# An expert layer in slot tiles: rows fetched two tiles ahead of the weights, a shared product in two parts, an eviction on another engine

## The chip, the cores and the metric

The kernel runs on one core of one Trainium2 chip. The time is the device time of one execution in microseconds (us); lower is better. Times of several executions are given by their median, and beside them stands one execution that the hardware profiler recorded, from which every row below is taken. TensorE is called PE in the rows (PEld is its weight load), VectorE is DVE, ScalarE is ACT, GpSimd is POOL, SyncE is SP. SPq and ACTq are the instructions with which SP and ACT issue DMAs.

## What is computed

The reference is four layers over 16 x 64 tokens of width 512, each added to its input after a layer norm: a cross attention, a small mixture of low-rank adapters, a second cross attention, and a mixture of experts with a shared expert. The change touches only the last one:

```python
gu_s = x2 @ shared_w_gate_up.T                 # shared expert, 2 x 512 wide
g_s, u_s = jnp.split(gu_s, 2, axis=-1)
shared_out = jax.nn.silu(g_s) * u_s @ shared_w_down.T
probs = jax.nn.softmax(x2 @ gate_w.T, axis=-1) # 16 experts
topk_vals, topk_idx = jax.lax.top_k(probs, 2)
...
gu = jnp.einsum('th,eih->eti', x2, w_gate_up)  # experts, 2 x 128 wide
g, u = jnp.split(gu, 2, axis=-1)
out_e = jnp.einsum('eti,ehi->eth', jax.nn.silu(g) * u, w_down)
return jnp.einsum('eth,te->th', out_e, combine) + shared_out
```

## The kernel before

The 1024 tokens lie in 8 tiles of 128 rows (PAIRS). For the experts each token is written twice, once for each of its two experts, into a list `xs` in DRAM by an indirect DMA on POOL (L542). The list is cut into 31 slot tiles of 128 rows (SLOT_TILES), each of which belongs to one expert; its number is read at run time from `tile_expert`. The result of a slot tile goes to a list `ys` in DRAM, from which POOL gathers the rows again at the end (L566), and DVE adds them to X (L1131, `add_routed`).

The products of the gate and up weights are made in split precision: each operand is split into a high and a low part, and three matmuls (L1258 to L1260, the helper `three`) stand for one. For slot tile s the work is:

- SP fetches the 128 rows from `xs` into `slot_rows_in` (L397, tile name CTX) and the down weights of the expert into one of four buffers (L400; their tile names are lora_in, lora_out, w1k and w1v). Both have four buffers (RAW = 4).
- PE turns the rows (four transposes, L1592, `turn_slots`). ACT writes the high part SXh (L758), DVE the low part SXl (L1196).
- The gate and up weights of all experts lie in SBUF (GU). ACT writes their high part Wh (L754, `gu_high`), POOL their low part Wl (L551, `split_gu`, with a tiny instruction L550 in front). Both have two buffers, so tile s + 2 takes over the buffer of tile s: `gu_high` of s + 2 waits until the products of s are done.
- PE makes the 12 products of gate and up (L1258 to L1260). ACT takes the tanh of the gate half (L780, tile name Vs), DVE makes the activated values in two steps (L1215, L1219), PE transposes them (L1618), ACT evicts this (AT, L785), PE multiplies by the down weights (L1627), ACT evicts the product into Yst (L770, tile name CTX, `result`), and ACT issues the store into `ys` (L763).

Every engine runs its own program of steps s = 0 to 34 in order (`slot_step`, the middle part as a hardware loop over four steps), and semaphores join them. At step s PE turns the rows of tile s + 1, makes the gate and up products of tile s, transposes the activated values of tile s - 1 and makes the down product of tile s - 2. At step s ACT does SXh of s + 1, the tanh of s, AT of s - 1, the eviction of s - 3, Wh of s + 2 and the store of s - 4, in this order. DVE does SXl of s + 1 and the two activation steps of s. On SP `fetch(s)` issues the rows of tile s once the rows of tile s - 4 have been turned, and then waits for the down product of tile s - 4 before it issues the down weights of tile s.

After the 31 slot tiles come the last two of the four chunks of the shared expert. Their gate and up weights are loaded by SP into the buffers of the slot rows (`late_gu`, L391), split by ACT and POOL as tiles 31 and 32, and multiplied by `gate_up(1, q)` on all tokens; q counts chunk and token half. `gate_up(1, 0)` stands in PE's step 31, ahead of the last transpose and the down products of tiles 29 and 30. Their down weights are split by two pairs of DVE instructions (`split_down`, L1204 and L1206) in DVE's steps 31 and 32.

Of the kernel before, what the change touches and what calls it, by code (L numbers as in the profile page):

```python
# [41 lines left out]
TOP_K = 2  # L42
# [9 lines left out]
def build(nc, io):  # L52
    with ExitStack() as ctx:
# [219 lines left out]
        def raw_dn(r):  # L273
            return raw_down[r]

        def slot_rows(list_, k):

            return list_[ds(k, 1)].rearrange("o p n -> (o p) n")
# [55 lines left out]
        @block.sync  # L334
        def _(sp):
            sp.dma_start(CTX[:, 0:1, :], ctx_rows[:, 0:1]).then_inc(ld_ctx[0], 16)
            for c in range(4):
                sp.dma_start(X[:, 2 * c:2 * c + 2, :], x_rows[:, 2 * c:2 * c + 2]).then_inc(ld_x[c], 16)
            sp.wait_ge(ld_wqk, 8 * 16)
            sp.wait_ge(ld_wv, 4 * 16)  # L340
            sp.dma_start(CTX[:, 1:, :], ctx_rows[:, 1:]).then_inc(ld_ctx[1], 16)
            sp.dma_start(lora_in[:, :, 0:P], io["lora_a"]).then_inc(ld_wb, 16)
            sp.dma_start(lora_in[:, :, P:P + LORAS], io["lora_r"]).then_inc(ld_wb, 16)
            sp.dma_start(lora_out[:, :], io["lora_b"]).then_inc(ld_wb, 16)
            sp.dma_start(br[:, :], io["br"].partition_broadcast(P)).then_inc(ld_wb, 16)
            sp.dma_start(w1q[:, :, :, :], io["w1q"]).then_inc(ld_wc, 16)
            sp.dma_start(w1k[:, :, :], io["w1k"]).then_inc(ld_wc, 16)
            sp.dma_start(w1v[:, :, :], io["w1v"]).then_inc(ld_wc, 16)
            sp.dma_start(w1o[:, :, :], io["w1o"]).then_inc(ld_wc, 16)
            sp.dma_start(gate_t[:, :, :], io["gate"]).then_inc(ld_wc, 16)  # L350
            for v in range(2):
                sp.dma_start(Wraw[:, v, :], io["w_all"][EXPERTS + v]).then_inc(ld_w[v], 16)

            sp.wait_ge(a_kps, PAIRS)
            sp.dma_start(CTXT[:, :, :], io["ctx_t"]).then_inc(ld_ctxt, 16)

            sp.wait_ge(zeroed, ZEROED)
            for r in range(FILLS):
                sp.dma_start(xs_fill[:, r], zeros[:, :].unsqueeze(1).broadcast_to([P, FILL, D])).then_inc(xs_filled, 16)

            def load_gu(first, last):
                for e in range(first, last):
                    sp.dma_start(GU[:, e, :], io["w_all"][e][:, 0:W_GU]).then_inc(ld_gu, 16)

            sp.wait_ge(c_wl, 1)
            load_gu(14, 16)
            sp.wait_ge(c_qps, PAIRS)
            load_gu(12, 14)
            sp.wait_ge(c_pt, UNITS * PAIRS)
            load_gu(0, 4)  # L370
            sp.wait_ge(c_pv, UNITS * PAIRS)
            load_gu(4, 8)
            sp.wait_ge(g_l, PAIRS)
            sp.wait_ge(g_cp, PAIRS)
            sp.wait_ge(g_lps, PAIRS)
            load_gu(8, 12)

            sp.wait_ge(g_chain, WEIGHED + ROUTE_STEPS)
            sp.wait_ge(d_wl, 2)

            def fetch(base, s):

                n, r = counter(base), s % RAW
                if s < SLOT_TILES:
                    e = sp.value_load(tile_expert[0:1, ds(n(s), 1)], min_val=0, max_val=EXPERTS - 1)
                    w = io["w_all"][ds(e, 1)].rearrange("o p n -> (o p) n")
                else:
                    w = io["w_all"][EXPERTS + 2 + s - SLOT_TILES]
                    sp.wait_ge(r_xt, s - 1)
                    c = s - SLOT_TILES  # L390
                    sp.dma_start(late_gu[c], w[:, 0:W_GU]).then_inc(ld_late[c], 16)  # L391
                if s < SLOT_TILES:
                    if s >= RAW:
                        sp.wait_ge(r_xt, n(s - RAW + 1))
                    if s == 0:
                        sp.wait_ge(dispatched, 16 * TOP_K * PAIRS)
                    sp.dma_start(slot_rows_in[:, r, :], slot_rows(io["xs"], n(s))).then_inc(ld_slots[r], 16)  # L397
                if s >= RAW:
                    sp.wait_ge(r_down, n(s - RAW + 1))
                sp.dma_start(raw_dn(r), w[:, W_GU:W_COLS]).then_inc(ld_dn[r], 16)  # L400

            for s in range(HEAD):
                fetch(None, s)
            with sp.Fori(0, LAPS) as i:
                for s in range(HEAD, HEAD + RAW):
                    fetch(i, s)
            for s in range(HEAD + RAW * LAPS, WEIGHTS):
                fetch(None, s)
            for t in range(PAIRS):
                sp.wait_ge(d_sum, t + 1)  # L410
                sp.dma_start(out_rows[:, t, :], X[:, t, :]).then_inc(d_out, 16)
            sp.wait_ge(d_out, 16 * PAIRS)
# [157 lines left out]
        def _(act):  # L570
# [191 lines left out]
                act.wait_ge(r_y, n(s + 1))  # L762
                act.dma_start(slot_rows(io["ys"], n(s)), Yst[:, r, :]).then_inc(st_y[r], 16)  # L763

            def result(base, s):
                n, r = counter(base), s % RAW
                act.wait_ge(r_down, n(s + 1))
                if s >= RAW:
                    act.wait_ge(st_y[r], laps(base, s - RAW))
                act.activation(Yst[:, r, :], bank(6 + s % 2), ACT.Copy).then_inc(r_y, 1)  # L770

            def slot_step(base, s):
                n, v = counter(base), s % 2
                if s + 2 < WEIGHTS:
                    w_gu = raw_gu(act, base, s + 2)
                if s + 1 < SLOT_TILES:
                    slots_high(base, s + 1)
                if s < SLOT_TILES:
                    act.wait_ge(r_gu, n(s + 1))
                    act.activation(TH[:, v, :], bank(v)[:, 0:INTER], ACT.Tanh, scale=0.5).then_inc(r_th, 1)  # L780
                if 1 <= s <= SLOT_TILES:
                    act.wait_ge(r_tr, n(s))
                    if s >= 3:
                        act.wait_ge(r_down, n(s - 2))
                    act.activation(AT[:, 1 - v, :], bank(3 - v)[:, 0:P], ACT.Copy).then_inc(r_at, 1)  # L785
                if 3 <= s < SLOT_TILES + 3:
                    result(base, s - 3)
                if s + 2 < WEIGHTS:
                    gu_high(base, s + 2, w_gu)
                if s >= 4:  # L790
                    store(base, s - 4)
# [16 lines left out]
        def _(dve):  # L808
# [390 lines left out]
            def split_down(c):  # L1199
# [5 lines left out]
                dve.wait_ge(r_whd, c + 1)  # L1205
                dve.tensor_tensor(Wl[:, v, w], raw_dn(s % RAW), Wh[:, v, w].bitcast(F32), op=ALU.subtract).then_inc(r_wld, 1)  # L1206

            def slot_step(base, s):
                n, v = counter(base), s % 2
                if s + 1 < SLOT_TILES:  # L1210
                    slots_low(base, s + 1)
                if s < SLOT_TILES:
                    g, up = bank(v)[:, 0:INTER], bank(v)[:, INTER:2 * INTER]
                    dve.wait_ge(r_th, n(s + 1))
                    dve.scalar_tensor_tensor(A1[:, v, :], TH[:, v, :], 1.0, g, ALU.add, ALU.mult).then_inc(r_a1, 1)  # L1215
                    dve.wait_ge(r_a1, n(s + 1))
                    if s >= 2:
                        dve.wait_ge(r_tr, n(s - 1))
                    dve.tensor_tensor(A2[:, v, :], up, A1[:, v, :], op=ALU.mult).then_inc(r_act, 1)  # L1219
                elif s < WEIGHTS:  # L1220
                    split_down(s - SLOT_TILES)
# [30 lines left out]
        def _(pe):  # L1252
# [282 lines left out]
                pe.matmul(bank(5)[:, 0:EXPERTS], all_ones[:, :], picked_sum[:, :], start=True, stop=True).then_inc(g_rank, 1)  # L1535


            def gate_up(k, q):
                v = (q + k) % 2
                if k:  # L1540
                    pe.wait_ge(r_wlg, SLOT_TILES + q % 2 + 1)
# [2 lines left out]
                if q >= 2:  # L1544
                    pe.wait_ge(d_act, SHARED_UNITS * k + q - 1)
                tokens = slice(HALF_TILES * (q // 2), HALF_TILES * (q // 2 + 1))
                for part, done in enumerate((d_g, d_u)):
                    out = bank(2 * part + v).rearrange("p (a n) -> p a n", a=HALF_TILES)
                    for h in range(HC):
                        w = slice((2 * h + part) * INTER, (2 * h + part + 1) * INTER)  # L1550
                        last = three(out, Wh[:, v, w], Wl[:, v, w], XNTh[:, tokens, h, :], XNTl[:, tokens, h, :], h == 0,
                                     h == HC - 1)
                    last.then_inc(done, 1)

            def down(k, q):
                v = (q + k) % 2
# [39 lines left out]
            def slot_step(base, s):  # L1596
# [1 line left out]
                if s + 1 < SLOT_TILES:  # L1598
                    turn_slots(base, s + 1)
                if s == SLOT_TILES:  # L1600
                    pe.wait_ge(r_at, SLOT_TILES - 1)
                    pe.wait_ge(r_act, SLOT_TILES - 1)
                    gate_up(1, 0)
                if s < SLOT_TILES:
                    pe.wait_ge(r_wlg, n(s + 1))
                    pe.wait_ge(r_xl, n(s + 1))
# [22 lines left out]
            turn_slots(None, 0)  # L1629
            run_slots(pe, slot_step)  # L1630
            pe.wait_ge(r_at, SLOT_TILES)
            gate_up(1, 1)
            pe.wait_ge(r_y, SLOT_TILES)
            down(1, 0)
# [49 lines left out]
```

## Time and profile before

| | us |
|---|---|
| median of 3 runs | 560.73 (560.37 to 564.98) |
| the profiled execution | 557.39 |
| its span, from the first to the last instruction | 555.7 |
| mean granted clock of TensorE | 0.966 of full speed |
| busy: PE, PEld, DVE, ACT, POOL | 471.4, 360.9, 341.7, 251.6, 260.1 |

The busy times are those of the whole span, in which several layers with different limits follow one another; a matmul that is recorded as busy is not one at its peak, as matmuls overlap. The slot tiles run from about 388 us to 506 us of the span, and the last shared products from there to the end.

### The profile page before, as it was taken

What the parts mean: (1) busy time and instruction counts of PE and PEld (TensorE: products, weight loads), DVE (VectorE), ACT (ScalarE), POOL (GpSimd) and SP (SyncE); (2) the same over time, 40 slices, a digit from 0 to 9 for tenths busy, and PEclk for the clock granted to TensorE, in tenths of its full rate; (3) what the DMA queues carried; (4) which work ended last, traced back from release to release, by engine and by line L of the source; (5) the groups of instructions that cost most, each with busy time, mean ns of one, the idle gap of its engine ahead of it and who ended that gap; (6) DMA issues with size and microseconds to landing.
All of it is one profiled execution on the core that took longest, in us unless ns stands there. A gap on an engine that the chain in (4) does not pass through costs nothing.

```text
span 555.7 us, 10609 instructions
## 1 busy us (share of the span) xinstructions
PE 471.4 (85%) x3463; PEld 360.9 (65%) x3463; DVE 341.7 (61%) x684; ACT 251.6 (45%) x539; POOL 260.1 (47%) x261
## 2 busy tenths in 40 slices
PE   0688999999978789999999958999777788888993
PEld 0456666666746578888888638878655556655772
DVE  4667767677586567787777957555432333335277
ACT  0465565665634344454344305203466676662310
POOL 3455554645571463123331206258567667664460
PEclk9799999999999999999999986799999999998997
DMA  6920000004950020000000170425566676774573
GB/s 191 367 97 2 1 0 0 1 1 155 405 199 0 1 77 2 1 0 0 0 0 16 61 302 2 151 112 192 173 189 218 201 214 213 215 219 158 171 224 135
DMA packets 29919, 64.80 MB, mean 117 GB/s; under 512 B 4672, under 2 KB 5184, under 8 KB 29504
## 3 DMA queue, kind: packets, MB, share of 16 engines
q1 hardware_dynamic: 21824, 47.77, 25.4%
q0 software_dynamic: 2560, 8.39, 4.6%
q10 hardware_dynamic: 5504, 8.23, 4.2%
q8 instruction: 18, 0.29, 0.2%
q14 instruction: 13, 0.11, 0.1%
HBM read 41.58 MB, written 22.81 MB: 116 GB/s over the span
## 4 chain that ended last, share of the span: by engine, by line
PE 47%; issue 15%; POOL 11%; DVE 9%; DMA 9%; ACT 4%; SPq 3%; POOLq 1%; DVEq 0%; ACTq 0%
PE banks L1258 7%; DMA CTX<-xs 7%; PE banks L1259 6%; PE banks L1260 6%; PE banks L1412 5%; POOL GU L475 4%; PE banks L1469 3%; POOL xs L542 3%; POOL GU L473 3%; PE banks L1627 3%; PE banks L1455 2%; PE banks L1592 2%; PE banks L1296 2%; PE banks L1308 1%; DMA X<-in_x 1%
## 5 line engine op out<-in xcount | busy, mean ns | idle before, releaser
L551 POOL TENSOR_TENSOR Wl<-GU,Wh 128x1024 fp32r<-128x1024 f32 x31 | 73.4, 2368 | 0.1
L601 ACT ACTIVATE GU<-banks,neg_max 128x512 f32<-128x512 f32 x64 | 43.4, 683 | 41.2 <-DVE neg_max L887 41.2
L473 POOL TENSOR_TENSOR GU<-GU,rsums 128x512 f32<-128x512 f32 x32 | 34.8, 1089 | 57.3 <-DVE rsums L892 57.3
L1196 DVE TENSOR_TENSOR SXl<-banks,SXh 128x512 fp32r<-128x512 f32 x31 | 21.4, 692 | 59.2 <-ACT SXh L758 59.2
L1258 PE MATMUL banks<-Wh,SXh 128*128 128x256 f32 (+1 forms) x156 | 51.1, 327 | 7.8 <-DVE SXl L1148 6.1
L512 POOL TENSOR_TENSOR XNTh<-KTh,block_mask 128x512 fp32r<-128x512 f32 x16 | 16.7, 1043 | 80.8 <-DVE KTl L980 80.8
L887 DVE TENSOR_REDUCE neg_max<-banks 128x1 f32<-128x512 f32 x64 | 41.0, 684 | 13.8 <-PE banks L1296 13.8
L1308 PE MATMUL banks<-ident,GU 128*128 128x128 f32 x256 | 39.3, 286 | 11.1 <-POOL GU L473 5.9
L1260 PE MATMUL banks<-Wh,SXl 128*128 128x256 f32 (+1 forms) x156 | 48.2, 309 | 0.0
L1259 PE MATMUL banks<-Wl,SXh 128*128 128x256 f32 (+1 forms) x156 | 48.1, 308 | 0.0
L689 ACT ACTIVATE GU<-banks 128x512 f32<-128x512 f32 x32 | 19.1, 596 | 55.2 <-PE banks L1455 55.2
L1308 PEld LDWEIGHTS banks<-ident,GU 128*128 128x128 f32 x256 | 28.0, 143 | 23.3 <-POOL GU L475 9.5
L1592 PEld LDWEIGHTS banks<-ident,CTX 128*128 128x128 f32 x124 | 13.3, 140 | 43.4 <-DMA CTX<-xs 38.2
L1592 PE MATMUL banks<-ident,CTX 128*128 128x128 f32 x124 | 20.0, 284 | 21.6 <-DMA CTX<-xs 21.4
L1258 PEld LDWEIGHTS banks<-Wh,SXh 128*128 128x128 f32 x156 | 29.9, 192 | 11.2 <-DVE SXl L1148 7.0
L1322 PE MATMUL banks<-GU,Vs 128*64 128x128 f32 x512 | 34.8, 279 | 0.0
L475 POOL TENSOR_TENSOR GU<-GU,rsums 128x512 f32<-128x512 f32 x32 | 33.4, 1044 | 0.0
L754 ACT ACTIVATE Wh<-GU 128x1024 fp32r x31 | 33.0, 1064 | 0.6 <-issue 0.6
L1033 DVE RECIPROCAL crec<-banks 128x128 f32<-128x128 f32 x32 | 30.4, 949 | 3.6 <-PE banks L1469 3.6
L1322 PEld LDWEIGHTS banks<-GU,Vs 128*64 128x64 f32 x512 | 27.3, 136 | 7.8 <-issue 7.0
L1260 PEld LDWEIGHTS banks<-Wh,SXl 128*128 128x128 f32 x156 | 29.9, 192 | 1.7
L1259 PEld LDWEIGHTS banks<-Wl,SXh 128*128 128x128 f32 x156 | 30.0, 192 | 1.5
(213 smaller groups left out, 1228.0 us busy)
## 6 DMA issues: line engine op xcount, KB each, us to landing
xs<-zeros SPq DMA_DIRECT2D x8, 1024.0 KB, 13.9
GU<-in_w_all SPq DMA_DIRECT2D x16, 512.0 KB, 5.2
CTX<-xs SPq DMA_DIRECT2D x31, 256.0 KB, 2.8
ys<-CTX ACTq DMA_DIRECT2D x31, 256.0 KB, 2.0
lora_in<-in_w_all SPq DMA_DIRECT2D x9, 256.0 KB, 2.7
X<-in_x SPq DMA_DIRECT2D x4, 512.0 KB, 5.9
CTX<-in_ctx_t SPq DMA_DIRECT2D x1, 2048.0 KB, 8.4
lora_out<-in_w_all SPq DMA_DIRECT2D x8, 256.0 KB, 2.7
```

Source lines behind the costliest of these rows:

```text
L473: gp.tensor_tensor(p_rows(n, 0), p_rows(n, 0), rsums[:, 2 * n:2 * n + 1].broadcast_to([P, D]), op=ALU.mult).then_inc(a_norm, 1)
L475: gp.tensor_tensor(p_rows(n, 1), p_rows(n, 1), rsums[:, 2 * n + 1:2 * n + 2].broadcast_to([P, D]), op=ALU.mult).then_inc(a_norm, 1)
L551: gp.tensor_tensor(Wl[:, v, 0:W_GU], w_gu, Wh[:, v, 0:W_GU].bitcast(F32), op=ALU.subtract).then_inc(r_wlg, 1)
L601: act.activation(p_rows(n, b), bank(s_bank), ACT.Exp, bias=neg_max[:, s_bank:s_bank + 1], accum_out=sums[:, 2 * n + b:2 * n + b + 1]).then ...
L754: act.activation(Wh[:, v, 0:W_GU], w_gu, ACT.Copy).then_inc(r_whg, 1)
L887: dve.tensor_reduce(neg_max[:, s_bank:s_bank + 1], bank(s_bank), AX.X, ALU.max, negate=True).then_inc(a_max, 1)
L1258: pe.matmul(out, lhs_h, rhs_h, start=first, stop=False)
L1259: pe.matmul(out, lhs_h, rhs_l, start=False, stop=False)
L1260: return pe.matmul(out, lhs_l, rhs_h, start=False, stop=final)
L1308: last = pe.transpose(bank(4 + b)[:, sc * P:(sc + 1) * P], p_rows(n, b)[:, sc * P:(sc + 1) * P], ident[:, :])
L1322: last = pe.matmul(bank(PV)[half[b], n * P:(n + 1) * P], Vs[:, p % 2, sc, half[b]], PT[:, n % 2, b, sc * P:(sc + 1) * P], start=(sc == 0), ...
L1592: last = pe.transpose(bank(4 + v)[:, h * P:(h + 1) * P], slot_rows_in[:, r, h * P:(h + 1) * P], ident[:, :])
```

## The change

Three things change. On SP the rows of slot tile s are now followed by the down weights of tile s - 2 in place of those of tile s; each of the two keeps its own wait. The late gate and up weights of the shared expert keep their wait and their place in the order of the rows, so that they too now come ahead of the down weights of tiles 29 and 30. On PE `gate_up` takes the parts to make (gate is 0, up is 1): `gate_up(1, 0)` makes its gate part in step 31 as before and its up part after the last down product; the wait for the evicted transposes in front of the gate part is gone. The eviction of the down product moves from ACT's step, between AT and Wh, to the start of DVE's step, as a `tensor_copy`.

```diff
-            def fetch(base, s):
+            def fetch_rows(base, s):
+                n, r = counter(base), s % RAW
+                if s >= RAW:
+                    sp.wait_ge(r_xt, n(s - RAW + 1))
+                if s == 0:
+                    sp.wait_ge(dispatched, 16 * TOP_K * PAIRS)
+                sp.dma_start(slot_rows_in[:, r, :], slot_rows(io["xs"], n(s))).then_inc(ld_slots[r], 16)
+
+            def fetch_down(base, s):
                 n, r = counter(base), s % RAW
...
                 if s >= RAW:
                     sp.wait_ge(r_down, n(s - RAW + 1))
                 sp.dma_start(raw_dn(r), w[:, W_GU:W_COLS]).then_inc(ld_dn[r], 16)
+
+            def fetch(base, s):
+                if s < SLOT_TILES:
+                    fetch_rows(base, s)
+                elif s < WEIGHTS:
+                    c = s - SLOT_TILES
+                    sp.wait_ge(r_xt, s - 1)
+                    sp.dma_start(late_gu[c], io["w_all"][EXPERTS + 2 + c][:, 0:W_GU]).then_inc(ld_late[c], 16)
+                if s >= 2:
+                    fetch_down(base, s - 2)
...
-            for s in range(HEAD + RAW * LAPS, WEIGHTS):
+            for s in range(HEAD + RAW * LAPS, WEIGHTS + 2):
                 fetch(None, s)
```

```diff
             def slot_step(base, s):          # ACT
...
-                if 3 <= s < SLOT_TILES + 3:
-                    result(base, s - 3)
...
+            def result(base, s):             # DVE
+                n, r = counter(base), s % RAW
+                dve.wait_ge(r_down, n(s + 1))
+                if s >= RAW:
+                    dve.wait_ge(st_y[r], laps(base, s - RAW))
+                dve.tensor_copy(Yst[:, r, :], bank(6 + s % 2)).then_inc(r_y, 1)
+
             def slot_step(base, s):
                 n, v = counter(base), s % 2
+                if 3 <= s < SLOT_TILES + 3:
+                    result(base, s - 3)
                 if s + 1 < SLOT_TILES:
                     slots_low(base, s + 1)
...
-            def gate_up(k, q):               # PE
+            def gate_up(k, q, parts=(0, 1)):
...
-                for part, done in enumerate((d_g, d_u)):
+                for part in parts:
...
-                    last.then_inc(done, 1)
+                    last.then_inc((d_g, d_u)[part], 1)
...
                 if s == SLOT_TILES:
-                    pe.wait_ge(r_at, SLOT_TILES - 1)
                     pe.wait_ge(r_act, SLOT_TILES - 1)
-                    gate_up(1, 0)
+                    gate_up(1, 0, (0,))
...
             pe.wait_ge(r_at, SLOT_TILES)
+            gate_up(1, 0, (1,))
             gate_up(1, 1)
```

## Rows read from the trace of the kernel before

**Rows 1.** Stretches: width, busy of PE, PEld, DVE, ACT, POOL, clock, DMA share, GB/s.
```profile
399.00:498.00 99.00, 80.16 (x509) 58.97 (x509) 34.13 (x81) 64.73 (x133) 68.02 (x54) 1.00 0.65 202
520.00:540.00 20.00, 20.00 (x89) 16.38 (x88) 10.40 (x17) 2.64 (x5) 15.41 (x16) 1.00 0.68 199
```
**Rows 2.** PE's wait from 399 to 498 us: us in total, times, longest.
```profile
PE banks L1592 <- DMA CTX<-xs: 18.6, 21, 2.0
```
**Rows 3.** SP's own waits from 399 to 500 us, same columns.
```profile
SPq L400 <- PE banks L1627: 54.6, 27, 6.5
```
**Rows 4.** Order of time, 401 to 406 us, SP and PE: start, us, instruction.
```profile
402.81 0.33 SPq L397 DMA_DIRECT2D CTX<-xs  x1
...
405.78 0.66 PE L1592 MATMUL banks<-ident,CTX 128*128 128x128 f32 x4 [1.31 <-DMA CTX<-xs]
```
**Rows 5.** Order of time, first products of tiles 2, 3 and 30.
```profile
399.03 0.38 PE L1258 MATMUL banks<-Wh,SXh 128*128 128x256 f32 x1 [1.52 <-POOL Wl L551]
...
401.85 0.36 PE L1258 MATMUL banks<-Wh,SXh 128*128 128x256 f32 x1
...
501.49 0.39 PE L1258 MATMUL banks<-Wh,SXh 128*128 128x256 f32 x1
```
**Rows 6.** Order of time, ACT and POOL from 396 to 405 us.
```profile
396.62 2.35 POOL L551 TENSOR_TENSOR Wl<-GU,Wh 128x1024 fp32r<-128x1024 f32 x1
...
400.72 0.28 ACT L780 ACTIVATE Vs<-banks 128x128 f32<-128x128 f32 x1 [1.85 <-PE banks L1260]
...
401.05 1.06 ACT L754 ACTIVATE Wh<-GU 128x1024 fp32r x1
...
402.39 2.38 POOL L551 TENSOR_TENSOR Wl<-GU,Wh 128x1024 fp32r<-128x1024 f32 x1
...
403.87 0.60 ACT L770 ACTIVATE CTX<-banks 128x512 f32<-128x512 f32 x1
404.35 1.07 ACT L754 ACTIVATE Wh<-GU 128x1024 fp32r x1
```
**Rows 7.** Two lines on DVE: count, duration in ns, first and last start.
```profile
L898 DVE COPY GU<-banks x32: 672/683/693, 26.2 to 149.9; 128x512 f32<-128x512 f32 x32
...
L1204 DVE CAST Wh<-lora_in x1: 2631/2631/2631, 507.3 to 507.3; 128x512 fp32r<-128x512 f32 x1
```
**Rows 8.** DVE's groups by form: count, busy us, mean ns, idle before.
```profile
L1196 DVE TENSOR_TENSOR SXl<-banks,SXh 128x512 fp32r<-128x512 f32 x31 | 21.4, 692 | 59.2 <-ACT SXh L758 59.2
...
L1219 DVE TENSOR_TENSOR Vs<-banks,Vs 128x128 f32<-128x128 f32 x31 | 9.0, 292 | 1.9
```
**Rows 9.** Two stretches, columns as in Rows 1.
```profile
440.00:454.70 14.70, 11.82 (x77) 8.52 (x76) 5.08 (x12) 9.92 (x21) 10.09 (x8) 1.00 0.71 216
394.00:396.00 2.00, 2.00 (x20) 2.00 (x20) 1.18 (x3) 1.22 (x3) 0.00 (x0) 1.00 1.00 307
```
**Rows 10.** Order of time, the first tiles, SP, DVE and PE.
```profile
389.90 0.34 SPq L397 DMA_DIRECT2D CTX<-xs  x1
...
392.29 0.69 DVE L1196 TENSOR_TENSOR SXl<-banks,SXh 128x512 fp32r<-128x512 f32 x1 [1.51 <-ACT SXh L758]
...
393.51 0.37 PE L1258 MATMUL banks<-Wh,SXh 128*128 128x256 f32 x1
```
**Rows 11.** Order of time, late weights and the first shared product.
```profile
498.47 0.46 SPq L391 DMA_DIRECT2D CTX<-in_w_all  x1
...
502.65 1.06 ACT L754 ACTIVATE Wh<-CTX 128x1024 fp32r<-128x1024 f32 x1 [1.29 <-DMA CTX<-in_w_all]
...
506.42 0.47 PE L1258 MATMUL banks<-XNTh,Wh 128*128 128x512 f32 x1 [2.27 <-POOL Wl L551]
...
515.37 0.79 PE L1258 MATMUL banks<-XNTh,Wh 128*128 128x512 f32 x1
```
**Rows 12.** Two stretches of that product, columns as in Rows 1.
```profile
507.40:510.80 3.40, 3.40 (x9) 2.62 (x8) 3.24 (x2) 0.00 (x0) 2.26 (x1) 0.50 0.08 25
511.00:513.40 2.40, 2.40 (x12) 1.92 (x12) 0.00 (x0) 0.00 (x0) 0.00 (x0) 1.00 0.00 0
```

More of the change, by code:

```diff
@@ L388, in fetch @@
                     w = io["w_all"][EXPERTS + 2 + s - SLOT_TILES]
[L389 to L397, printed above, removed]
                 if s >= RAW:
@@ L763, in store @@
                 act.dma_start(slot_rows(io["ys"], n(s)), Yst[:, r, :]).then_inc(st_y[r], 16)
[L765 to L770, printed above, removed]
             def slot_step(base, s):
```

## The prediction

> **What bounds the kernel now.** I read the stretches first, to see which engine is full while the slot tiles run. From 399 to 498 us none is: PE works 80.2 of 99.0 us, POOL 68.0, ACT 64.7, DVE 34.1, the DMA engines are at 0.65, and TensorE has its full clock [rows 1]. So it is a chain of waits, and the list of waits says which: PE stood idle 18.6 us, 21 times, in front of the turning of the slot rows, until their DMA had landed [rows 2]. The question is then why the rows come late. SP's own list answers it: SP stood 54.6 us, 27 times, at the issue of the down weights, until a down product had freed their buffer [rows 3]. SP issues in order, and the next tile's rows stand behind that wait though their own buffer is free. In order of time it is one line: rows issued at 402.81, turned at 405.78, 2.97 us later, and PE idle for the last 1.31 us of them [rows 4].
>
> The rate follows from the first products. Tile 2 starts at 399.03 and tile 30 at 501.49: 102.46 us for 28 tiles, 3.66 us each. Tile 3, which found its rows ready, starts 2.82 us after tile 2 [rows 5]: this is about what PE needs by itself.
>
> **Rows ahead of the weights.** Nothing is added: the same DMAs are issued in another order. After the change the rows of tile s + 1 stand behind the down weights of tile s - 2, which wait for the down product of tile s - 6, at the end of PE's step s - 4; their own wait, the turning of tile s - 3, is over by then. PE wants them at the start of step s, so three steps lie between, over 8 us at any rate that PE can reach, for the 2.97 us of a fetch. The wait goes. The down weights of a tile are issued on the same event as before and lose nothing. What is late next is the larger of two cycles.
>
> One is PE's 2.82 us per tile. The other goes over the two buffers of Wh and Wl. From the first product of tile 2 (399.03) it is 1.69 us to the tanh (400.72), 0.33 to Wh of tile 4 (401.05), 1.34 to the start of Wl (402.39), 2.38 for Wl, and 0.06 from the end of a Wl to the product (396.62 + 2.35 = 398.97, against 399.03): 5.80 us for two tiles, 2.90 each [rows 5, 6]. In that step ACT had no eviction yet. From the next one on the eviction stands between AT and Wh, 403.87 to 404.35 [rows 6], 0.48 us more: 6.28 us, 3.14 each. Today this is hidden by the wait for the rows.
>
> **The eviction on DVE.** It takes the 0.48 us out of the cycle. Rows alone would run 28 tiles in 28 x 3.14 = 87.9 us, 14.6 less than now; with the eviction gone from ACT it is 14 x 5.80 = 81.2 us, **21.3 less**. The rate itself no row shows, since no two tiles in a row ran like that. Its ends are PE's floor, 28 x 2.82 = 79.0, and the cycle as it is with 0.48 us of something else in it, 87.9: two chains of nearly equal length can lose that much to each other. I take 81.2, because the row of tile 4 shows each link of this very cycle.
>
> What DVE pays: copies of this shape out of PSUM took 0.67 to 0.69 us, all 32 of them [rows 7]. DVE's tile is now 0.69 + 2 x 0.29 = 1.27 us (two activation steps of like length, of which one is shown) [rows 8]; with the copy 1.96 of 2.90. The copy stands first in DVE's step and waits for the down product of tile s - 3, which ends PE's step s - 1, and for an old store. Queued behind it are SXl of s + 1 and the activation of s. SXl has to wait for the turning and for SXh (0.60 us, as long as an eviction on ACT) in any case, so the copy lies beside them; and PE needs SXl only a step later. I cost it at nothing; without that cover it would be 0.69 us on a chain with more than a step to spare.
>
> The Trainium skill (VectorE: DVE Perf Modes, the section on the TRN2 errata) speaks against the move: out of PSUM it gives VectorE 120 cycles at 0.96 GHz and ScalarE 172 at 1.2 GHz beside one cycle per element, an estimate of 658 against 570 ns here. The rows agree in direction, 0.69 against 0.60 [rows 6, 7]. By that rule alone the move would lose 31 x 0.09 = 2.8 us. But the eviction leaves a cycle on ACT and enters slack on DVE, so the sum goes by the cycle.
>
> **DMA.** Per tile 3 x 262 KB move (rows, down weights, store). A share of 0.71 went with 216 GB/s, and a stretch at 1.00 with 307 [rows 9], so the engines can carry about 305 GB/s: 2.58 us per tile, 89% of 2.90. That is close, but it doesn't bind, and three steps of lead absorb slower landings.
>
> **The start.** The rows of tile 1 stood behind the down weights of tile 0 and were issued at 389.90. Now they go about 1 us earlier, but the first product (393.51) also needs SXl of tile 0, which ends at 392.98 [rows 10]. The gain lies between 0 and 0.5; I take **0.4**.
>
> **The late weights.** Today `late_gu` 0 is issued at 498.47, behind the down weights of tile 30, and lands so late that ACT idles 1.29 us before Wh of tile 31 (502.65); the shared product starts at 506.42, 4.93 us after tile 30 [rows 5, 11]. Now it waits only for the turning of tile 29, a step earlier, while ACT wants it about 4.9 us after tile 28's first product; it took 4.2 us (498.47 to 502.65). So it just arrives, and tile 31 follows tile 30 by one step of 2.90: **2.0 less**. If it lands 1 us later this shrinks to 1.0.
>
> **The first shared product.** Today it runs partly at 0.50 of the clock, the lower of the two levels (1.2 GHz), after PE had idled 2.27 us: 9 matmuls in 3.4 us, against 12 in 2.4 us at full clock, where 9 take 1.8 [rows 11, 12]. If PE no longer idles, the clock should stay up: **1.6 less**, or 0 if it falls all the same. The split itself takes no work out: 12 of 24 matmuls move behind two down products. It sends the last tiles to `ys` some 3 us sooner, and POOL's gather starts sooner, but PE is busy without a gap afterwards (20.00 of 20.00 us from 520 [rows 1]), so the end doesn't see it. From 515.37 on, the 40 us to the end move as a block: 0.
>
> **Sum.** 21.3 + 0.4 + 2.0 + 1.6 = 25.3 us. The profiled execution took 557.39, 1.7 over its span of 555.7, and would take 532.1; the median of the runs, 3.3 above it, goes from 560.7 to **535.4**.
>
> **Rivals.** First, the wait for the rows turns into one for a full DMA system: at 89% load landings spread, and the rate becomes 3.2 us per tile (a load of 0.8, a little above today's 0.71). 28 x 3.2 = 89.6, 8.4 more than forecast: 543.8. For it speaks how near 2.58 is; against it that only latency grows, and the lead covers three steps.
>
> Second, the end keeps its stall: late weights beside down weights and stores land as late as today, PE idles, and the clock falls. 2.0 and 1.6 are lost: 539.0.
>
> Third, slower: each eviction on DVE is held by POOL's subtraction. The two casts of the late down weights ran on DVE while POOL was subtracting, and the second took 2.63 us [rows 7]. If the copies were held like that, DVE would need 2.63 + 1.27 = 3.90 us per tile, 109.2 us for 28, 6.7 more than now, and the small gains at the end would drown behind it: 567.4. It decides from 2.39 us per eviction on. Against it: the 32 copies out of PSUM never exceeded 0.693 us, though POOL worked in those stretches too; the casts read SBUF. The Trainium skill (SBUF — State Buffer, Who interferes with whom) counts copies and casts among what can take the port pair shared with GpSimd, and lets the second to issue block fully; by that rule alone it would be this rival.
>
> Fourth, the order doesn't do what it says, because the rows still reach SP behind a wait that ends late: 560.
>
> **Chances.** Forecast 0.70, second rival 0.15, first 0.10, third 0.03, fourth 0.02. The range runs from 531, where PE's floor holds (2.2 less than 81.2) and runs differ by 1 to 2 us, to 542, which takes in the second rival and the upper rate (6.7 more than 81.2): it leaves out about 0.15. A measurement here can tell about 1% from no change; faster by more than that 0.95, within it 0.02, slower 0.03.
>
> **What would show it.** In the profile after: PE's waits for the slot rows near zero and SP's wait standing where nobody is late; 28 tiles from tile 2 to 30 in 79 to 88 us; PE waiting for Wl in small pieces, if for anything; DVE copies of 0.69 us; a DMA share near 0.9; the first shared product about 3 us after tile 30, at full clock. Wrong would be: PE waiting for SXl (DVE late), landings above 8 us, or copies above 1 us.

## The result and the profile after

The changed kernel took 534.86 us in the median of 4 runs (534.3 to 535.44), the kernel before 560.55 (558.79 to 564.98, 4 runs, those shown ahead of the prediction among them). The ratio is 0.953, with an interval of 0.9474 to 0.9587. The forecast was 535.4, faster. The profiled execution after took 534.31 us, its span 532.6 at a mean granted clock of 0.961; against the span of 555.7 before this is 23.1 us less.

First the waits. These are PE's, POOL's, ACT's and DVE's from 402 to 476 us, in the changed kernel: us in total, times, longest. The line of [rows 2] is not among them: no wait of PE for the slot rows is listed any more, and Wl, the low part that POOL makes, holds PE up once, for 0.2 us.

```profile
ACT Vs L784 <- PE banks L1271: 20.4, 26, 1.3
...
POOL tick L561 <- ACT Wh L765: 9.2, 25, 0.7
...
PEld banks L1269 <- POOL Wl L562: 0.2, 1, 0.2
```

SP's own list from 395 to 480 us still has the wait of [rows 3], 31.0 us where it was 54.6. It didn't have to go away: the rows now stand ahead of it, so nobody is late by it.

```profile
SPq L400 <- PE banks L1637: 31.0, 25, 4.8
```

The stretches of the changed kernel, columns as in [rows 1]: PE is busy 76.05 of 77.0 us where it was 80.2 of 99.0, and the DMA share in the stretch that answers to [rows 9] is 0.82. The records of matmuls overlap (0.28 us each, starting 0.11 to 0.12 us apart), so this alone doesn't say that PE sets the rate; two experiments below decide it.

```profile
399.00:476.00 77.00, 76.05 (x504) 60.61 (x503) 50.91 (x106) 52.81 (x108) 67.64 (x54) 1.00 0.77 253
440.00:454.70 14.70, 14.70 (x101) 11.76 (x99) 9.89 (x21) 10.31 (x21) 12.86 (x11) 1.00 0.82 267
```

In order of time, the lines that answer to [rows 5] and [rows 11]: first products of tile 2, of tile 30, of the first shared product, and of the second. The 28 tiles take 482.43 - 401.46 = 80.97 us, where they took 102.46.

```profile
401.46 0.39 PE L1269 MATMUL banks<-Wh,SXh 128*128 128x256 f32 x1 [0.95 <-POOL Wl L562]
...
482.43 0.39 PE L1269 MATMUL banks<-Wh,SXh 128*128 128x256 f32 x1 [0.38 <-POOL Wl L562]
...
485.25 0.47 PE L1269 MATMUL banks<-XNTh,Wh 128*128 128x512 f32 x1 [0.20 <-POOL Wl L562]
...
492.69 0.39 PE L1269 MATMUL banks<-XNTh,Wh 128*128 128x512 f32 x1
```

SP issued the first slot rows at 388.36 us before and at 390.07 after. With that and the lines above the spans come apart into six pieces:

| piece of the span | before | after | difference | forecast |
|---|---|---|---|---|
| start to the issue of the first rows | 388.36 | 390.07 | +1.71 | 0 |
| from there to tile 2 | 10.67 | 11.39 | +0.72 | -0.4 |
| tile 2 to tile 30 | 102.46 | 80.97 | -21.49 | -21.3 |
| tile 30 to the first shared product | 4.93 | 2.82 | -2.11 | -2.0 |
| first to second shared product | 8.95 | 7.44 | -1.51 | -1.6 |
| from there to the end | 40.33 | 39.91 | -0.42 | 0 |

The first piece holds layers that the change doesn't touch; their 1.71 us are a difference between two executions.

The steady step of the changed kernel, from the products of one tile to those of the tile that takes over its buffer, answers to [rows 6]. From the product (418.81) it is 1.72 us to the tanh, 0.36 to Wh, 1.27 to the start of Wl, 2.36 for Wl, and 0.06 to the product at 424.58: 5.77 us for two tiles, 2.89 each, against a forecast of 5.80. The eviction (the COPY on DVE) stands beside it.

```profile
418.81 0.39 PE L1269 MATMUL banks<-Wh,SXh 128*128 128x256 f32 x1
...
420.53 0.28 ACT L784 ACTIVATE Vs<-banks 128x128 f32<-128x128 f32 x1 [0.74 <-PE banks L1271]
...
420.89 1.05 ACT L765 ACTIVATE Wh<-GU 128x1024 fp32r x1
...
421.50 0.69 DVE L1215 COPY CTX<-banks 128x512 f32<-128x512 f32 x1
...
422.16 2.36 POOL L562 TENSOR_TENSOR Wl<-GU,Wh 128x1024 fp32r<-128x1024 f32 x1
...
424.58 0.38 PE L1269 MATMUL banks<-Wh,SXh 128*128 128x256 f32 x1
```

Last the eviction by itself, all 31 of them (count, shortest, median, longest in ns): none was held, with POOL busy 67.6 of 77 us beside them.

```profile
L1215 DVE COPY CTX<-banks x31: 683/692/693, 404.2 to 490.9; 128x512 f32<-128x512 f32 x31
```

The Trainium skill (VectorE: DVE Perf Modes, the section on the TRN2 errata) gives 120 cycles plus one per element out of PSUM, an estimate of 658 ns; 692 were measured, and the measured figure counts.

### The profile page after: what moved, and what is told of

Its sections match the earlier page's. It is cut to its first block, busy times and chain, and to the rows that moved or that the text cites. A ratio compares the mean times of both kernels' runs of the same rounds, so it can differ in the third digit from the quotient of the medians.

```text
span 532.6 us, 10614 instructions
## 1 busy us (share of the span) xinstructions
PE 470.1 (88%) x3463; PEld 366.0 (69%) x3463; DVE 360.6 (68%) x715; ACT 236.8 (44%) x508; POOL 260.0 (49%) x261
## 4 chain that ended last, share of the span: by engine, by line
PE 57%; issue 14%; POOL 11%; DVE 10%; ACT 4%; DMA 1%; POOLq 1%; DVEq 0%; SPq 0%; ACTq 0%
PE banks L1269 9%; PE banks L1271 7%; PE banks L1270 7%; PE banks L1423 5%; PE banks L1637 5%; POOL GU L486 4%; PE banks L1480 3%; POOL GU L484 3%; POOL xs L553 3%; PE banks L1466 3%; PE banks L1603 2%; PE banks L1531 2%; PE banks L1319 2%; PE banks L1307 2%; DMA X<-in_x 1%
## 5 line engine op out<-in xcount | busy, mean ns | idle before, releaser
L1269 PE MATMUL banks<-Wh,SXh 128*128 128x256 f32 (+1 forms) x156 | 52.2, 334 | 8.2 <-DVE SXl L1150 6.1
L1423 PEld LDWEIGHTS banks<-GU 128*128 128x128 f32 x256 | 29.7, 192 | 1.4 <-issue 0.8
L1423 PE MATMUL banks<-GU 128*128 128x128 f32 x256 | 29.9, 275 | 0.0
```

Of the source, the lines that this page charges most:

```text
L1269: pe.matmul(out, lhs_h, rhs_h, start=first, stop=False)
L1423: last = pe.matmul(by_head[:, :, hd, :], w1q[:, h, hd, :], XNT[:, p % 2, h, :], start=(h == 0), stop=(h == HC - 1))
```

## The experiments

The theory: the 21 us come from the order on SP, which takes the wait for the rows away, and the rate is then that of the cycle over the two buffers of Wh and Wl, out of which the eviction takes 0.48 us. Rivals: the eviction by itself, or the split, gives the gain; the new rate is set by PE or by the DMA system and not by the cycle; two tiles of lead are needed, or more. The diffs are against the changed kernel, where they don't say that they are on the kernel before, and leave out what only follows from the lines shown. Ratios are against the kernel before, run on the same chip.

**One part alone: the rows.** The eviction stays on ACT and `gate_up(1, 0)` in one piece; only SP's order is new.

```diff
# ACT, as before
+                if 3 <= s < SLOT_TILES + 3:
+                    result(base, s - 3)
# DVE
-                if 3 <= s < SLOT_TILES + 3:
-                    result(base, s - 3)
```

> The kernel before with the new order on SP alone; the eviction stays on ACT, the shared product in one piece. Theory (two limits one behind the other): the wait for the rows goes, and the cycle over the two Wh and Wl buffers with the eviction still in it, 6.28 us for two tiles, sets the rate: 28 tiles in about 88 us (102.5 before), PE waiting for Wl. With some 2 us at the late weights about 543. Rival (the eviction on ACT was never in a cycle, the rows were all): 28 tiles in 81, about 536.

Measured: 542.44 us (538.74 to 542.79), ratio 0.962 [0.9541, 0.9699]. Tile 2 starts at 402.53, tile 30 at 489.55: 87.02 us, 3.11 each, against 3.14 of the cycle with the eviction in it. Waits from 402 to 489 us, columns as above: PE now waits for POOL's low part.

```profile
PEld banks L1269 <- POOL Wl L562: 5.2, 11, 1.3
PE banks L1269 <- POOL Wl L562: 4.0, 14, 1.0
```

What follows: the order on SP alone is worth 102.46 - 87.02 = 15.4 us of the 21.5 in these tiles, and the next bound is the cycle. (Against the 105.4 us that the next two variants take with the old order it would be some 18.)

**One part alone: the eviction.** SP's order and the shared product as before, the eviction on DVE.

```diff
-            def fetch_rows(base, s):
-            def fetch_down(base, s):
+            def fetch(base, s):              # as before: rows of s, then weights of s
```

> The kernel before with only the eviction moved to DVE. Theory: the wait for the rows is still last, so the shorter Wh cycle is hidden: 28 tiles in 101 to 103 us, 559 to 561. Rival (the eviction was half of the gain by itself): 28 tiles in 95, about 553. DVE's copies 0.69 us in either.

Measured: 564.54 us (561.72 to 567.81, 10 runs), ratio 1.0035 [1.0, 1.007]. The 28 tiles took 105.44 us. PE waits for the rows as before; this is the line of [rows 2], from 402 to 507 us:

```profile
PE banks L1592 <- DMA CTX<-xs: 20.9, 17, 2.1
```

The same edit that is worth 87.02 - 81.04 = 6.0 us beside the new order (next but one) is worth nothing, or a little less than nothing, without it: the eviction was hidden by the wait for the rows.

**One part alone: the split.**

```diff
# on the kernel before
-                    pe.wait_ge(r_at, SLOT_TILES - 1)
-                    gate_up(1, 0)
+                    gate_up(1, 0, (0,))
...
             pe.wait_ge(r_at, SLOT_TILES)
+            gate_up(1, 0, (1,))
```

> The kernel before with only gate_up(1, 0) in two parts. Theory: PE's work is the same and the late weights still come late, so the first shared product still starts about 4.9 us after tile 30 and its first part runs partly at the lower clock: 559 to 561, and the gather starts about 3 us sooner without an effect at the end. Rival (the split itself took the stall out): 557.

Measured: 562.79 us (558.77 to 565.03, 10 runs), ratio 1.0002 [0.9966, 1.0039]; 28 tiles in 105.32 us, and 4.57 from tile 30 to the shared product. Nothing in the time. One expectation failed: PE idled 1.94 us ahead of the first shared product, and still its matmuls, but for the first, took 0.39 to 0.40 us each, at a clock of 1.00 (513.3 to 516.3 us); at 0.50, in the kernel before, they took 0.63. From the first shared product to the second it was 7.74 us.

```profile
513.33 0.47 PE L1258 MATMUL banks<-XNTh,Wh 128*128 128x512 f32 x1 [1.94 <-POOL Wl L551]
...
515.49 0.39 PE L1258 MATMUL banks<-XNTh,Wh 128*128 128x512 f32 x1
```

**Rows and eviction, no split.**

```diff
                 if s == SLOT_TILES:
+                    pe.wait_ge(r_at, SLOT_TILES - 1)
-                    gate_up(1, 0, (0,))
+                    gate_up(1, 0)
...
-            gate_up(1, 0, (1,))
```

> The changed kernel without the split. Theory (the split is worth nothing): 28 tiles in 81 us, the first shared product about 3 us after tile 30 at full clock, 534 to 536. Rival (the split hides the eviction and transpose of the last tiles behind work, so that without it PE waits at the last down products): 1 to 2 us more, 536 to 537.

Measured: 535.75 us (535.4 to 535.92), ratio 0.9518 [0.9449, 0.9587]; 28 tiles in 81.04 us, 2.70 to the shared product, which ran at a clock of 1.00 from 486.5 to 491.7 us. This is the changed kernel's time to within 0.9 us: the split isn't needed for either gain, in the late weights or in the first shared product.

**The changed kernel again, with three relatives on one chip.** First the kernel itself, unchanged, so that the next three have their own yardstick.

> The changed kernel once more, beside the next three. Both theories: 534 to 536, and 28 tiles in 81 us.

Measured: 534.99 us (531.9 to 535.52), ratio 0.9525 [0.9476, 0.9575]; 28 tiles in 80.99 us.

**A shorter cycle.** ACT makes Wh of tile s + 2 right behind the tanh, ahead of AT.

```diff
                     act.activation(TH[:, v, :], bank(v)[:, 0:INTER], ACT.Tanh, scale=0.5).then_inc(r_th, 1)
+                if s + 2 < WEIGHTS:
+                    gu_high(base, s + 2, w_gu)
                 if 1 <= s <= SLOT_TILES:
...
-                if s + 2 < WEIGHTS:
-                    gu_high(base, s + 2, w_gu)
```

> The changed kernel with Wh of tile s + 2 ahead of the small eviction AT on ACT. Theory (the cycle over the Wh and Wl buffers sets the 2.89 us per tile): the cycle loses 0.16 us per two tiles, so the rate goes from 2.89 towards PE's 2.82: 28 tiles in 79 to 80, 1 to 2 us less than the changed kernel. Rival (PE by itself sets the rate): 81 as before.

Measured: 533.05 us (532.71 to 533.6), ratio 0.9503 [0.9465, 0.9541]; 28 tiles in 79.22 us, 2.79 to 2.85 each but for the last, 2.98. In order of time, two steps of it:

```profile
419.69 0.37 PE L1269 MATMUL banks<-Wh,SXh 128*128 128x256 f32 x1
...
421.39 0.28 ACT L784 ACTIVATE Vs<-banks 128x128 f32<-128x128 f32 x1 [0.71 <-PE banks L1271]
...
421.56 1.05 ACT L765 ACTIVATE Wh<-GU 128x1024 fp32r x1
...
422.84 2.37 POOL L562 TENSOR_TENSOR Wl<-GU,Wh 128x1024 fp32r<-128x1024 f32 x1
...
425.34 0.36 PE L1269 MATMUL banks<-Wh,SXh 128*128 128x256 f32 x1
```

From tanh to Wh it is now 0.17 us, not 0.36, and Wl is done at 422.84 + 2.37 = 425.21, ahead of the product at 425.34. So the cycle is no longer what ends last; the steps are at the 2.82 us that PE needs per tile, and the 0.07 us between them and the changed kernel's 2.89 belong to the cycle.

**A longer cycle.** POOL's tiny instruction ahead of Wl is made three times (it computes nothing that is used).

```diff
-                gp.tensor_tensor(tick[:, s % RAW:s % RAW + 1], iota_k[:, 0:1], iota_k[:, 0:1], op=ALU.mult)
+                for k in range(3):
+                    at = s % RAW + RAW * k
+                    gp.tensor_tensor(tick[:, at:at + 1], iota_k[:, 0:1], iota_k[:, 0:1], op=ALU.mult)
```

> The changed kernel with three of the tiny POOL instructions ahead of each Wl in place of one, about 0.30 us more on the cycle. Theory (the cycle sets the rate): 2.89 + 0.15 = 3.04 us per tile, 28 tiles in 85, 4 us more than the changed kernel. Rival (PE sets the rate, the cycle has slack): 81 to 82, no more than 1 us.

Measured: 539.3 us (539.13 to 539.81), ratio 0.9619 [0.958, 0.9658]; 28 tiles in 84.71 us. The three ticks (start, us), and below them PE's wait for Wl from 403 to 486 us:

```profile
420.59 0.47 POOL L563 TENSOR_TENSOR tick<-iota_k 1x1 f32<-1x1 f32 x3
```

```profile
PEld banks L1271 <- POOL Wl L564: 3.4, 13, 0.4
```

One tick was 0.18 us; 0.29 us more per step of the cycle makes 14 x 0.29 = 4.1 for 28 tiles, and 84.71 - 80.99 = 3.7 were lost. A piece of DMA or of PE as the bound would have swallowed it.

**One tile of lead instead of two.**

```diff
-                if s >= 2:
-                    fetch_down(base, s - 2)
+                if s >= 1:
+                    fetch_down(base, s - 1)
```

> The changed kernel with the rows one tile ahead of the down weights in place of two. Theory (a lead of two steps, 5.8 us, covers landings of up to 4.2): 28 tiles in 81, no waits for rows, the time of the changed kernel. Rival (two tiles are needed): PE waits for the rows again, over 82 us.

Measured: 535.6 us (534.69 to 535.89), ratio 0.9552 [0.9514, 0.959]; 28 tiles in 81.78 us. The rows landed later here, in 3.3 us in the median and up to 5.1. One wait of PE for them in the whole stretch from 402 to 482 us, which made one step 3.72 us long:

```profile
PE banks L1603 <- DMA CTX<-xs: 0.7, 1, 0.7
```

One tile of lead is nearly enough; the second buys this one wait, and is within what these runs can tell from nothing.

**The order at the end.** POOL gathers the last four tiles first, and DVE adds them to X ahead of `activated(1, 2)`; the first four are added behind the last activation, no longer ahead of it. The same sums are made in another order; the diff leaves out POOL's loop and the waits that go with it.

```diff
+        ROUTED = (*range(PAIRS // 2, PAIRS), *range(PAIRS // 2))
...
+            for t in range(HALF_TILES, PAIRS):
+                add_routed(t)
             activated(1, 2)
...
-            for t in range(5):
-                add_routed(t)
             activated(1, 3)
             act_low(1, 3)
-            for t in range(5, PAIRS):
+            for t in range(HALF_TILES):
                 add_routed(t)
```

> The changed kernel with another order at the end: POOL gathers token tiles 4 to 7 first, DVE adds them to X before the third shared product is activated (it idled there), and adds tiles 0 to 3 after the fourth. Theory (the end doesn't see the earlier gather because DVE keeps five additions, 7.3 us, between the last gate and up product and its activation): the last down product follows without PE idling and at full clock, some 4 to 5 us less, about 530. Rival (the gather lands too late for this, so DVE waits for it ahead of the activation): the time of the changed kernel or more, 535 to 540.

Measured: 530.53 us (528.62 to 533.54), ratio 0.9446 [0.9388, 0.9504]. In the changed kernel, in order of time, the last down products start behind 5.56 us of idle PE, since DVE has the routed sums of five tiles (513.0 to 520.3 us) ahead of the last activation; they then run at 0.52 of the clock (a stretch, columns as in [rows 1]):

```profile
494.64 1.02 POOL L577 DMA_INDIRECT CTX<-ys,slot  x1 [6.53 <-DMA ys<-CTX]
...
523.15 0.80 PE L1269 MATMUL banks<-Wh,SXh 128*128 128x512 f32 x1 [5.56 <-DVE SXl L1150]
```

```profile
522.00:528.60 6.60, 5.43 (x12) 3.84 (x12) 6.09 (x10) 0.37 (x1) 0.00 (x0) 0.52 0.00 1
```

In this variant the last down products, from 517.06 on, follow the matmuls ahead of them with no gap, at a clock of 1.00; a routed sum stands far ahead of them. From the second shared product to the end it is 35.29 us, where the changed kernel has 39.91.

```profile
505.12 0.75 DVE L1137 SCALAR_TENSOR_TENSOR X<-CTX,topw,X 128x512 f32<-128x512 f32 x1 [1.28 <-DMA GU<-ys,slot]
...
516.83 0.39 PE L1275 MATMUL banks<-Wh,SXl 128*128 128x512 f32 x1
517.06 0.40 PE L1273 MATMUL banks<-Wh,SXh 128*128 128x512 f32 x1
```

**PE kept busy at the start.** Twelve transposes without use ahead of the first turning and eight behind the second, to see what the granted clock costs there.

```diff
+                if s == 0:
+                    keep_busy(8)
...
+            def keep_busy(times):
+                for _ in range(times):
+                    pe.transpose(bank(2)[:, 0:P], earlier[:, :], ident[:, :])
+
+            keep_busy(12)
             turn_slots(None, 0)
```

> The changed kernel with 12 transposes into an unused bank ahead of the first turning and 8 behind the second, so that PE idles less while the first rows land. Theory (the first products run at the lower clock because PE stood idle): full clock from the first product on, tile 2 starts 0.7 to 1 us sooner after tile 0, 534. Rival (the clock falls there whatever PE does): as the changed kernel, and the transposes cost up to 1 us.

Measured: 534.94 us (533.81 to 535.77), ratio 0.9504 [0.946, 0.9549], against 0.9525 [0.9476, 0.9575] of the changed kernel: no difference. Tile 0's products ran at a clock of 1.00 in its profile. But they did so in other executions without any filler, as the next table shows, so this run doesn't settle whether the filler did it.

For all thirteen profiled executions, the issue of the first rows, the first products of tiles 0 and 2, the us between them, and the granted clock of the stretch in which tile 0's products run:

| kernel | rows issued | tile 0 | tile 2 | rows to tile 0 | tile 0 to tile 2 | clock |
|---|---|---|---|---|---|---|
| before | 388.36 | 393.51 | 399.03 | 5.15 | 5.52 | 1.00 |
| eviction alone (old order) | 391.57 | 397.19 | 404.00 | 5.62 | 6.81 | 0.50 |
| split alone (old order) | 391.25 | 396.63 | 403.44 | 5.38 | 6.81 | 0.50 |
| changed | 390.07 | 394.94 | 401.46 | 4.87 | 6.52 | 0.57 |
| rows alone | 391.03 | 395.90 | 402.53 | 4.87 | 6.63 | 0.54 |
| rows and eviction | 391.55 | 396.31 | 402.80 | 4.76 | 6.49 | 0.58 |
| changed, again | 391.64 | 396.50 | 402.01 | 4.86 | 5.51 | 1.00 |
| Wh first | 391.48 | 396.29 | 402.73 | 4.81 | 6.44 | 0.59 |
| three ticks | 390.31 | 395.40 | 402.48 | 5.09 | 7.08 | 0.50 |
| one tile of lead | 389.92 | 394.71 | 401.28 | 4.79 | 6.57 | 0.56 |
| end reordered | 389.61 | 394.48 | 401.14 | 4.87 | 6.66 | 0.53 |
| PE kept busy | 392.36 | 397.33 | 402.88 | 4.97 | 5.55 | 1.00 |
| end reordered, Wh first (next) | 388.28 | 393.02 | 398.55 | 4.74 | 5.53 | 1.00 |

Three of these stretches, columns as in [rows 1]: the split alone, the changed kernel, the changed kernel again.

```profile
396.60:399.00 2.40, 2.40 (x14) 2.40 (x12) 0.69 (x1) 0.60 (x1) 0.00 (x0) 0.50 0.98 313
```

```profile
394.90:397.30 2.40, 2.36 (x12) 2.39 (x13) 0.64 (x1) 0.00 (x0) 0.00 (x0) 0.57 0.96 303
```

```profile
396.40:398.90 2.50, 2.40 (x21) 2.44 (x22) 1.00 (x3) 0.75 (x2) 0.00 (x0) 1.00 0.89 281
```

**Both improvements together.** The end reordered and the shorter cycle in one kernel.

> The new order at the end together with Wh ahead of AT. Both theories: the two gains add, if each is what it seems, about 2 us less than the new order at the end alone: 528.

Measured: 527.84 us (524.91 to 530.46), ratio 0.94 [0.9342, 0.9459]: the lowest median here, ahead of both the kernel before and the changed one; from the reordered end alone these runs don't separate it, as the intervals overlap. The 28 tiles take 79.23 us, and 35.32 pass from the second shared product to the end. Its last down products, which the changed kernel ran at 0.52 of the clock, begin at 512.62 without a gap and run at full clock:

```profile
512.39 0.39 PE L1275 MATMUL banks<-Wh,SXl 128*128 128x512 f32 x1
512.62 0.40 PE L1273 MATMUL banks<-Wh,SXh 128*128 128x512 f32 x1
```

```profile
512.00:517.00 5.00, 3.58 (x16) 2.56 (x14) 4.89 (x8) 0.00 (x0) 0.00 (x0) 1.00 0.48 166
```

## Why the prediction came out, and where it did not

**The rows ahead of the weights: right.** The wait of [rows 2] went, with landings of 2.9 us in the median and 4.2 at most; rows alone ran at 3.11 us per tile where 3.14 stood. The fourth rival (the order does nothing) is refuted by the same run.

**The cycle and the eviction: right.** 80.97 us against 81.2, and 80.99 and 81.04 in two other executions with the same cycle. The single row of tile 4 [rows 6], on which this rested, showed a cycle of 5.80 us; it came out at 5.77. That it is this cycle and not PE or DMA is shown from both sides: 0.19 us less in it (Wh first) brought PE's floor, 79.22 us, and 0.29 us more (three ticks) cost 3.7 us. The lower end of the step, 79.0, was thus the floor, and the changed kernel was 2 us above it.

**The price on DVE: right.** The third rival asked for copies held to 2.63 us; the longest was 0.693. What POOL did hold is the cast from SBUF of the late weights, as in [rows 7]. In order of time, in the changed kernel: beside a subtraction of POOL the cast took 2.04 us, with POOL idle 0.42.

```profile
485.73 2.39 POOL L562 TENSOR_TENSOR Wl<-CTX,Wh 128x1024 fp32r<-128x1024 f32 x1
...
486.37 2.04 DVE L1206 CAST Wh<-w1v 128x512 fp32r<-128x512 f32 x1 [0.59 <-DMA w1v<-in_w_all]
...
489.88 0.42 DVE L1206 CAST Wh<-lora_in 128x512 fp32r<-128x512 f32 x1
```

By the Trainium skill (SBUF — State Buffer, Who interferes with whom) a cast can take the ports that VectorE shares with GpSimd, and an instruction with at most one SBUF input outside the two-port modes doesn't contend; both agree with these rows, 2.04 against 0.42 us for the cast and 0.69 us for every copy out of PSUM.

**DMA: the verdict right, the size off.** "A DMA share near 0.9" was 0.77 over the stretch and 0.82 at 267 GB/s in the part that answers to [rows 9]. At 267 GB/s a tile's 3 x 262 KB take 2.94 us, and 0.82 of these are 2.4 us of the DMA engines' time per tile, not the 2.58 that I got from a capacity of 305 GB/s: the share doesn't grow in step with what is moved, as 267 / 0.82 = 326 and [rows 9] has 307 at a share of 1.00. The first rival (3.2 us per tile) needs a system that is full, and PE's list from 402 to 476 us shows no wait for a landing.

**The start: missed, and in sign.** The step said 0.4 us less from the first rows to tile 2; the pair of profiles says 0.72 more. The step took the clock at tile 0's products for given, since [rows 9] show 1.00 there, from one execution. The table above takes the two apart. From the issue of the rows to tile 0 the old order took 5.15 to 5.62 us in three executions and the new one 4.74 to 5.09 in ten; at full clock it is 5.15 against 4.74 to 4.97, 0.2 to 0.4 less, inside the 0 to 0.5 of the step. From tile 0 to tile 2 it depends on the clock and not on the order: 5.51 to 5.55 at full clock, and 6.44 to 6.81 where some or all of tile 0's products ran at 0.50, the lower of the two levels (1.2 GHz); the 7.08 of the three ticks hold 0.29 of their own. So the move on SP was priced rightly, and the clock, worth about 1 us, was not priced at all. Why one execution gets the full clock there and another doesn't stays open; it isn't the change, as both orders show both.

**The late weights: right.** 2.11 us against 2.0. The issue moved to 476.75, and ACT reaches Wh of tile 31 at 481.46 with no wait for the DMA, where [rows 11] had 1.29 us. In order of time:

```profile
476.75 0.34 SPq L409 DMA_DIRECT2D CTX<-in_w_all  x1
...
481.46 1.06 ACT L765 ACTIVATE Wh<-CTX 128x1024 fp32r<-128x1024 f32 x1
```

**The first shared product: the size right, the reason open.** 1.51 us less against 1.6, and full clock. The split isn't needed for it: without it this product ran at full clock too, and the whole took 535.75 us against 534.86 and 534.99. The second rival (the stall at the end stays) is refuted. But the step laid the lower clock to the 2.27 us in which PE had idled, and that is not shown: in the split alone PE idled 1.94 us there and ran at full clock, while in the eviction alone, behind 2.98 us, some of these matmuls took 0.63 us again. With the old order this piece took 8.95, 8.59 and 7.74 us in three executions, so the term rests on one of them, as at the start.

**The end: the number right, the reason short.** The block moved by 0.42 us against 0. I argued that PE has no gap behind 520 us; that holds for the 20 us that I read, but 5.55 us of idle time stand further on, in front of the last down products, in both kernels. That the 0 came out in spite of it is luck. The gather did start earlier, 1.95 us behind the second shared product where it was 4.28, and nothing came of it: the split alone, with 1.13, has the same 5.55 us of idle time. DVE's order sets that gap, as the reordered end shows (ratio 0.9446 [0.9388, 0.9504], against 0.953 [0.9474, 0.9587] of the changed kernel). The two intervals overlap a little; the pieces don't, with 35.29 and 35.32 us to the end in the two kernels that have the new order there, against 39.91.

**The total.** The sum of the steps gave a span of 555.7 - 25.3 = 530.4; it was 532.6, 2.2 more: 1.71 us ahead of the first rows and 1.1 at the start, less 0.6 that the other pieces gave. I then kept the 3.3 us by which the median before stood above its profiled execution; after, the median stands 0.55 above it. The 2.2 too few and the 2.75 too many cancel almost, which is luck, so 535.4 against 534.86 says less for the sum than the pieces do. The 21.3 us for the tiles rest on one execution, too: the kernel before took 102.46 us in it, and two variants with the old order 105.44 and 105.32. Some 3 us more in these tiles in a usual execution of the kernel before would account for most of the 3.3 us of its median; that is not shown for the kernel itself.

## What to carry to other kernels

Where one engine issues several streams of DMAs in order, look at what each stream waits for: a wait that one stream needs late delays another that could go at once, and here a new order was repair enough, without more buffers. An edit off the critical path can be worth nothing alone and 6 us once the wait that covers it is gone, so price each edit against the bound that the others leave, and read the next bound as a cycle over its buffers. Before a term rests on the clock of one short stretch, look at that stretch in a second execution.

## What the runs showed of the hardware beside that

- With the old order the 28 tiles took 102.46 us in the kernel before and 105.44 and 105.32 in the two variants that keep it; without the waits for landings, and with the eviction on DVE, they took 80.97, 80.99 and 81.04 in three executions.
- The granted clock of tile 0's products was 1.00 in four of thirteen executions and 0.50 to 0.59 in nine. The changed kernel has one of each, 5.51 and 6.52 us from tile 0 to tile 2.
- Behind 1.94 us of idle PE the first shared product ran at full clock in one execution; behind 2.27 and 2.98 us, in two others, part of it ran at the lower level.
- A cast of 128x512 elements from SBUF took 0.42 us with POOL idle and 2.04 beside a subtraction of POOL, whereas copies of as many elements out of PSUM stayed at 0.69 in all 31 cases.
